# Attention stage of an audio block: the combined matrix is copied earlier on ScalarE, heads are masked earlier on VectorE, and GpSimd makes the normalisation's shift

## What was changed

ScalarE's normalisation of the next entry moves from before the copy of `m_wo` to the end of the step. VectorE's masking moves from after the reduction `x_amax` (L851) to before the reciprocal of the roots (L841). GpSimd computes -mean in an own tile and multiplies it by rstd; VectorE's single instruction for that goes.

```diff
+        neg_mean = sb("neg_mean", [TOK, T])
...
 # scalar, run(s)
-                if 0 < s and s + 1 < B:
-                    normalise(s + 1)
                 if has(3):
                     m = s - 3
                     act.wait_ge(mwo_done, m + 1)
...
                         act.activation(qT[:, par, c], QT[c][:, 0:N], ACT.Copy).then_inc(qT_ready, 1)
+                if 0 < s and s + 1 < B:
+                    normalise(s + 1)
...
 # gpsimd, run(s), has(3)
                     pool.wait_ge(mv_ready, 3 * m + 3)
+                    wait(pool, shift_ready, m)
                     pool.tensor_tensor(var_eps[:], mv[:, :, 1], eps[0:TOK], ALU.add).then_inc(veps_ready, 1)
-                    pool.wait_ge(veps_ready, m + 1)
+                    pool.tensor_scalar(neg_mean[:], mv[:, :, 0], -1.0, None, ALU.mult).then_inc(veps_ready, 1)
+                    pool.wait_ge(veps_ready, 2 * m + 2)
                     wait(pool, xn3_ready, 3 * (m - 1))
                     pool.tensor_tensor(rstd[:, mp], var_eps[:], neg_half[0:TOK], ALU.pow).then_inc(rstd_ready, 1)
+                    pool.wait_ge(rstd_ready, m + 1)
+                    pool.tensor_tensor(shift[:, mp], neg_mean[:], rstd[:, mp], ALU.mult).then_inc(shift_ready, 1)
...
 # vector, run(s)
-                if has(4):
-
-                    dve.wait_ge(rstd_ready, s - 3)
-                    dve.scalar_tensor_tensor(shift[:, par], mv[:, :, 0], -1.0, rstd[:, par], ALU.mult, ALU.mult
-                                             ).then_inc(shift_ready, 1)
...
+                if has(2):
+                    n = s - 2
+                    wait(dve, mwo_done, n - 1)
+                    dve.wait_ge(headm_done, n + 1)
+                    dve.tensor_tensor(head_m[:, par].rearrange("p c q -> p (c q)"), HEADM[:, 0:D],
+                                      head_mask[:].rearrange("p c q -> p (c q)"), ALU.mult).then_inc(headm_ready, 1)
+                if has(1):
+                    n, np_ = s - 1, 1 - par
                     inv = inv_norm[:, np_]
                     dve.wait_ge(root_ready, n + 1)
                     dve.reciprocal(inv, nr[:]).then_inc(newton, 1)
...
                                       apply_absolute_value=True).then_inc(x_amax_ready, 1)
-                if has(2):
-                    n = s - 2
-                    wait(dve, mwo_done, n - 1)
-                    dve.wait_ge(headm_done, n + 1)
-                    dve.tensor_tensor(head_m[:, par].rearrange("p c q -> p (c q)"), HEADM[:, 0:D],
-                                      head_mask[:].rearrange("p c q -> p (c q)"), ALU.mult).then_inc(headm_ready, 1)
```

## The program it belongs to

```python
# conv tower, then:
def attn(x):                       # x = layernorm(h), 32 x 375 x 256, 16 heads of 16
    q = l2norm(proj(Wq, bq)); k = l2norm(proj(Wk, bk)); v = proj(Wv, bv)
    sim = einsum('bhid,bhjd->bhij', q, k) / n ** sigmoid(m)
    return merge_heads(einsum('bhij,bhjd->bhid', sim, v)) @ Wo + bo
h = h + attn(layernorm(h))
h = h + ffn(layernorm(h))          # layernorm: (x - mean) / sqrt(var + 1e-5)
```

## Baseline

| | before |
|---|---|
| median of 3 runs | 2319.67 us (2317.32 to 2322.51) |
| profiled execution | 2322.35 us, span 2320.6 us |
| first transposes of the attention (L890) on TensorE | 969.35 us |
| 1000 to 1360 us: TensorE busy | 333.60 of 360 us |
| 1000 to 1360 us: VectorE busy | 313.83 of 360 us |
| 1000 to 1360 us: ScalarE busy | 185.40 of 360 us |
| 1000 to 1360 us: GpSimd busy | 149.51 of 360 us |
| 1000 to 1360 us: granted TensorE clock | 1.00 |
| TensorE idle before L962, put down to ScalarE's m_wo, same stretch | 11.1 us, 23 times |
| TensorE idle before L902, put down to VectorE's head_m, same stretch | 7.8 us, 23 times |

### Profiler output for the unedited kernel

One profiled execution on the slowest core, in us unless ns is written; L12 is line 12 of the kernel. 1 busy time (PEld: TensorE's weight loads), 2 busy tenths in 40 slices (PEclk: granted clock), 3 DMA queues, 4 the chain that ended last, 5 costly groups with the idle time before them and its releaser, 6 DMA issues. The chain is left out here.

```text
span 2320.6 us, 28757 instructions
## 1 busy us (share of the span) xinstructions
PE 2157.1 (93%) x10820; PEld 1805.1 (78%) x10820; DVE 1794.7 (77%) x2444; ACT 970.2 (42%) x1235; POOL 873.6 (38%) x859
## 2 busy tenths in 40 slices
PE   3899999999999999689999998699999989997999
PEld 2677777777777777477888887588878877887999
DVE  8877676667767667588888887377779989997776
ACT  3211111111111111245555554577659977654554
POOL 6533433333433333254333343133223323223554
PEclk8899999999999999799999999799999999998999
DMA  3111111111111111412222222377547768777993
GB/s 113 59 41 40 41 48 46 40 40 40 40 46 42 40 40 34 121 34 80 81 81 80 80 81 67 116 254 251 222 186 279 279 259 294 283 279 254 309 307 114
DMA packets 88941, 298.33 MB, mean 129 GB/s; under 512 B 10562, under 2 KB 50754, under 8 KB 77282
## 3 DMA queue, kind: packets, MB, share of 16 engines
q1 hardware_dynamic: 88384, 296.22, 36.9%
q10 hardware_dynamic: 418, 0.26, 0.1%
HBM read 159.74 MB, written 136.70 MB: 128 GB/s over the span
## 5 line engine op out<-in xcount | busy, mean ns | idle before, releaser
L587 PE MATMUL conv_bank<-conv_w,s_part 128*125 128x512 f32 x3840 | 903.0, 397 | 47.4 <-DVE s_part L477 23.2
L587 PEld LDWEIGHTS conv_bank<-conv_w,s_part 128*125 128x125 f32 x3840 | 719.2, 187 | 230.8 <-DVE conv_w L492 24.1
L1412 PE MATMUL ffn_pair<-x_part,gu_w 128*128 128x500 f32 x2592 | 596.4, 392 | 24.8 <-POOL x_part L1272 14.8
L1412 PEld LDWEIGHTS ffn_pair<-x_part,gu_w 128*128 128x128 f32 x2592 | 489.6, 190 | 131.5 <-POOL x_part L1272 15.8
L427 POOL TENSOR_TENSOR stream<-x_raw 128x252 f32<-128x252 f32 x320 | 218.9, 716 | 349.7 <-DVE s_part L477 349.7
L1272 POOL TENSOR_TENSOR x_part<-x_full,x_part 128x1000 fp32r<-128x1000 f32 x72 | 182.2, 2531 | 402.6 <-ACT x_full L1205 361.5
L382 ACT ACTIVATE s_part<-stream 128x1260 fp32r<-128x1260 f32 x64 | 80.4, 1257 | 425.6 <-PE conv_bank L587 400.6
L477 DVE TENSOR_TENSOR s_part<-stream,s_part 128x1260 fp32r<-128x1260 f32 x64 | 94.1, 1471 | 194.6 <-ACT s_part L382 194.6
L902 PE MATMUL att_bank<-qkv_w,xnT 128*125 128x256 f32 (+1 forms) x1152 | 213.2, 344 | 10.4 <-DVE head_m L857 9.6
L1570 PE MATMUL down_bank<-down_w,o_part 128*125 128x256 f32 x1728 | 205.7, 282 | 14.5 <-DVE o_part L1558 14.5
L1570 PEld LDWEIGHTS down_bank<-down_w,o_part 128*125 128x125 f32 x1728 | 205.5, 187 | 14.9 <-DVE o_part L1558 14.9
(11 more groups left out here) (178 smaller groups left out, 2858.2 us busy)
## 6 DMA issues: line engine op xcount, KB each, us to landing
g_dram<-g SPq DMA_DIRECT2D x24, 1500.0 KB, 5.9
g<-g_dram SPq DMA_DIRECT2D x24, 1500.0 KB, 6.2
o_dram<-g SPq DMA_DIRECT2D x21, 1500.0 KB, 5.9
x_raw<-in_xT SPq DMA_DIRECT2D x128, 187.5 KB, 2.5
h_dram<-h SPq DMA_DIRECT2D x64, 336.0 KB
h_rows<-h_dram SPq DMA_DIRECT2D x64, 336.0 KB
gs_dram<-gs SPq DMA_DIRECT2D x24, 750.0 KB, 3.9
gs_rows<-gs_dram SPq DMA_DIRECT2D x24, 750.0 KB, 7.4
```

What stands on the lines that cost most here:

```text
L587: mm = pe.matmul(conv_bank(s, i)[0:TOK], s_part[a_][:, c, ph, POS[i], grp:grp + TOK], conv_w[b_][:, w, POS[i]], start=(first and j == 0), ...
L1412: mm = pe.matmul(dst, gu_w[a_][:, c, w0:w0 + 128], parts[b_][:, c], start=(c == 0 and i == 0), stop=(c == CH - 1 and i == 2))
```

## Forecast, written ahead of the run

The prediction took TensorE to bound the attention; some 28 steps at 1.03 us less give 29 us, filling and draining 2 or 3 us more, with nothing changed behind the attention: 2289 us, range 2281 to 2301 us.

## On the chip

The kernel now needs 1.6% less time.

| | before | after |
|---|---|---|
| median | 2319.95 us (2317.32 to 2322.51, 4 runs) | 2283.65 us (2283.29 to 2284.38, 4 runs) |
| ratio to before, with 95% interval | | 0.9844 (0.9827 to 0.9861) |
| span of the profiled execution | 2320.6 us | 2281.6 us |

The kernel is 36.3 us faster. The 24 steady steps of the attention (from the q/k/v products of step 7 to those of step 31) carry most of it. The columns are the start and end of the stretch and its length in us, the busy time and number of instructions of TensorE, its weight loads, VectorE, ScalarE and GpSimd, the granted clock (1.00 is the upper of its two levels, 2.4 GHz), the share of DMA, and GB/s.

A forecast was written before the change was run, and what follows sets the result against it.

The forecast's parts named there:

- TensorE sets the pace: Attention: TensorE bounds a steady step of 14.31 us, interrupted by only two waits.
- both its waits would go: TensorE's waits, 0.43 us before the attention output and 0.34 us before the q/k/v products, vanish: at least 0.77 us per step.
- only because of the order of the other engines' work: Claimed cause of both waits: ScalarE normalises (1.57 us) before copying the matrix; VectorE makes the shift before other work.
- the 1.81 us: VectorE's time for the shift of 125x3 elements, said to delay all that follows it there.
- the shift would be ready sooner on GpSimd: Shift moved off VectorE: expected ready earlier than before, as it need not wait on GpSimd for a handover.
- The size of a step's gain: Steady attention step: forecast 13.28 us, 1.03 us less than before, from 12.47 us plus the row transposes.
- the row transposes: TensorE's transposes of rows in an attention step, counted at 0.81 us in the forecast step of 13.28 us.
- 28 equal steps: Some 28 full attention steps: 22 us gained by the waits alone, 29 us by the whole step.
- filling and draining: Start and end of the attention pipeline: a shorter chain there should give 2 or 3 us more.
- The way it could have become slower: Row transposes wait all 1.57 us for ScalarE's normalisation: 0.54 us more per step, 2335 us; slower by over 0.2%: chance 0.03.

## Looking back

### Why the prediction was right, and where its reasons were not

**The main cause.** Before the change, VectorE's shift, an instruction on 125 x 3 elements, was held up by GpSimd's addition of a bias to 125 x 768 elements that ran beside it. It took 1.80 us there and 0.17 us without that neighbour. VectorE's and ScalarE's next work in a step stood behind it, so the copy of the combined matrix and the masked heads came too late for TensorE in every steady step. The run that shows it adds nothing but a wait, so that the addition starts after the shift: the kernel took 2286.0 us against 2323.06 us, a ratio of 0.9848 (0.9832 to 0.9865), where the whole change had 0.9844 (0.9827 to 0.9861), and a steady step (one of the 24 from step 7 to step 31) took 13.04 us in both, against 14.32 us before.

**That TensorE sets the pace and that both its waits would go: right.** After the change TensorE shows no gap in 24 steady steps, 312.88 us busy of 312.88 us; before it was 324.74 of 343.72 us. The time, 2283.65 us, lies in the forecast range of 2281 to 2301 us, on the fast side of the forecast 2289 us.

**That both waits were late "only because of the order of the other engines' work": wrong.** This is the step that failed. With the shift alone on GpSimd and both old orders, the kernel took 2286.55 us (0.9850, 0.9834 to 0.9866) and a steady step 13.04 us, with no wait left. With both new orders and the shift still on VectorE it took 2301.95 us (0.9907, 0.9891 to 0.9924) and a step of 13.40 us: 0.28 us of the wait before the output stayed, most likely for a bias addition that VectorE, with 1.80 us spent on the shift, finished late. So the two orders are not needed in the steady steps once the shift is quick, and they do not suffice while it is slow; they do count in the four steps before (see the sum below). The prediction named the 1.81 us as a delay, but took it for the price of the instruction, and did not ask why 125 x 3 elements should take 1.81 us. The trace of before held the hint: the shift ended within 0.02 us of the GpSimd addition beside it, and lasted 2.69 us in an early step, beside a GpSimd instruction of 2.77 us.

The Trainium skill ("SBUF — State Buffer", section "Who interferes with whom") says that a VectorE instruction with two SBUF inputs contends with a GpSimd instruction that reads SBUF, that the port pair they share is an exclusive lock, and that the order of issue decides who blocks. The traces agree: the shift reads two SBUF tiles, began 0.06 us after the addition and ended 0.02 us after it. That the ports are the reason, no run here shows by itself; the runs show that the shift was slow beside the addition and quick without it. VectorE's q/k sums, which read one operand from PSUM, ran beside the same addition once the one wait was added, at a median of 0.681 us each, against 0.676 us before.

**That the shift would be ready sooner on GpSimd: right, but not for the reason given.** There it takes 0.19 us, right behind rstd and ahead of the addition in the same queue, which therefore can no longer run beside it. The prediction's reason was that the handover from GpSimd to VectorE would go. That was 0.35 us of idle time; with one wait added and the shift left on VectorE, the handover stayed (0.36 us) and the steady step still fell to 13.04 us.

**The size of a step's gain, forecast as 1.03 us: too small.** The steady step went from 14.32 to 13.04 us, by 1.28 us. The term that was mis-sized is the row transposes, entered at their busy time of 0.81 us; in an undisturbed run the next group starts 0.56 us after them. That is 0.25 us a step. Such an overlap, lost where TensorE has to wait, also explains why waits of 0.34 and 0.43 us in the trace were worth 0.59 and 0.60 us.

**The sum.** Forecast were 29 us from 28 equal steps and 2 to 3 us from filling and draining. In the traces, 343.72 - 312.88 = 30.8 us came from 24 steady steps and 65.88 - 56.36 = 9.5 us from the four steps before them, in some of which VectorE and GpSimd also quantise weights. With the shift moved alone these four steps gained 65.88 - 61.16 = 4.7 us, because TensorE waited less for the second normalisation (0.28 us instead of 2.48 us in step 4); the other 4.8 us came only with the two orders. The filling did not gain but lost 26.68 - 23.83 = 2.85 us, and the end gained 0.55 us. Together 38 us, of 39.0 us between the two spans; the medians differ by 36.3 us. At 1.03 us each the four early steps would have gained 4.1 us, so they gave about 5 us more than forecast, while filling and draining gave about 5 us less. That these two errors cancel is luck.

**The way it could have become slower: real, but only while the pipeline fills.** The fear was that TensorE would wait for the normalisation, now ScalarE's last work of a step. It does so twice, in the first steps. The timeline of TensorE after the change:

```profile
985.22 1.51 PE L891 MATMUL att_bank<-ident,xn 125*128 125x125 f32 x6 [3.90 <-ACT xn L718]
...
999.32 0.86 PE L891 MATMUL att_bank<-ident,xn 125*128 125x125 f32 x6 [2.63 <-ACT xn L718]
```

The numbers in brackets are what TensorE waited for those rows. With the shift moved alone, which leaves the normalisation where it was, the steps from 1 to 3 took 23.86 us, as before the change (23.83 us). After the second wait the products of step 3 took 8.10 us, at a granted clock of 0.79 in the mean, partly at the lower level of 1.2 GHz, where before the change they took 6.56 us at 1.00. In the steady steps ScalarE is ahead and no such wait appears.

### What to carry to other kernels

An instruction on very few elements that ends together with its neighbour on another engine may be held up by that neighbour: compare its start and end with those of GpSimd's instructions before counting its time as its price, and delay the neighbour to find out. Keeping the two apart, by putting the small one into GpSimd's queue ahead of the large one or by one wait, was worth more here than reordering the queues that it delayed (2286.55 and 2286.0 us against 2301.95 us). And a wait in front of a matmul cost more than the idle time that the trace showed, because the overlap with the group before it was lost as well: take start-to-start times from an undisturbed stretch.

### What the runs showed that was not expected

- One wait more, with all work left where it was, gained 1.5% of the whole kernel (2286.0 us against 2323.06 us). The addition that was made to wait lasted as long as before, 1.85 us, and its later start cost nothing.
- The hold-up is charged to the blocked instruction as busy time, 1.80 - 0.17 = 1.63 us a step, and not as idle time of VectorE. The 24 shifts of the steady steps counted 43.2 us before and 3.9 us with the wait; VectorE as a whole, where instructions overlap a little, counted 298.33 us and 263.70 us for the same 625 instructions.
- On GpSimd the three small steps on 125 x 3 elements took 0.19 us (the product), 0.23 us (the negated mean) and 0.88 us (the power).
